# Attention core of a macaron block: q products moved ahead of Y, B's passes one chunk earlier, X's steps spread over chunks 4 to 8, norms' limit at chunk 9, last block's variances two chunks later

## The chip, the cores and the metric

One core of one Trainium2 chip runs the kernel. The metric is device time in microseconds for one execution; the figure before the change is the median of three runs. The engines are TensorE (PE in the profile, its weight loads PEld), VectorE (DVE), ScalarE (ACT), GpSimd (POOL) and SyncE (SP, which only issues DMAs here). Each runs its own instructions strictly in the order in which the program lists them and waits for the others on semaphores.

## What is computed

```python
x = x + 0.5 * ffn(layernorm(x))          # 8 experts, top 2, capacity 512 rows
x = x + attn(layernorm(x))
x = x + 0.5 * ffn(layernorm(x))

def attn(x):                              # x: 8 sequences x 512 tokens x 128, 16 heads of 8
    q, k, v = silu(x @ Wq), l2_norm(silu(x @ Wk)), x @ Wv
    gk = log_sigmoid(x @ Wf1 @ Wf2)
    a = k * -sigmoid(x @ Wgamma) * exp(gk)
    def step(S, qt, kt, vt, at, gkt):     # one token, state S is 8 x 8 per head
        S = S * exp(gkt)[..., None]
        S = S + kt[..., None] * (at @ S + vt)[..., None, :]
        return S, qt @ S
    o = scan(step) * sigmoid(x @ Wog1 @ Wog2)
    return layernorm(o) * norm_w @ Wo
```

All data is fp32. The change touches nothing of what is computed, only when and in which order.

## The kernel before

The program is one launch in three stages, one after another: a feed-forward half with routing, the attention core, and a second feed-forward half. The change lies in `attention_core` alone.

**Blocks and chunks.** The 512 tokens of each sequence are cut into 8 blocks of 64 tokens (`NBK` = 8), and a block into 16 chunks of 4 tokens (`C` = 4, `NCH` = 16). All 8 sequences and 16 heads are worked on together. Inside a chunk, the coupling of its 4 tokens is a small triangular system, which is solved in advance. Four arrays come of it per block: A (from the products a·k), B (from the products q·k), Y (the solution for a, in `YF`, with the chunk's end decay in its last column) and X (the solution for v). From B, X and Y come Z and O (`ZO`), with which outputs are formed.

**Three blocks at once.** Every engine runs the same double loop, `for i in range(-2, NBK)` and in it `for c in range(NCH)`. In turn i, block i is in the recurrence; block j = i + 1 is prepared (A, B, X, Y, ZO); for block b = i + 2 the projections, norms and gates are made. In turns -2 and -1 there is no recurrence yet, and in turn 7 neither j nor b exists. The place of a step is its chunk number c: its instructions stand in each engine's list at that chunk, and whatever they wait for holds everything behind them on that engine. GpSimd alone has no chunk loop; it works through one list per turn.

**The recurrence**, per chunk: `form_E` on VectorE (L1633) multiplies Y by the state; `add_YS` on TensorE adds the head sums into the bank that holds X (the "u pass", att_ps_u, L1081); `new_state` on VectorE multiplies by K_bar (L1649) and reduces into the next state (L1651). Beside it, four chunks late, `form_E2` (L1643) multiplies Z by the state and TensorE collects the outputs (att_ps_o). `add_O` (L1655) comes at chunk 12. All of TensorE's matmuls of the core go through one helper, L1081.

**GpSimd's list in a turn**: `products_a` (a at L1475, decayed k at L1481, a·k at L1484), `start_Y` (decay L1491, Y's first factor L1496), `products_b` (q·k, L1502), `solve_Y` (L1511, L1512), `outputs` for steps 0 and 1 (q times decay L1521, then ZO from Y and from X at L1531, sums at L1534), `gamma_f` (L1541), `outputs` for steps 2 and 3, and `gate_o` (L1547). In `outputs`, GpSimd waits once, ahead of the first ZO product, for Y, for X's copy and for the last spread of B. In the last turn it adds the attention's result to the tokens, three quarters of them (`add_attention`, L1564 and L1566).

**TensorE's passes for block j**: pa13 at chunk 2, pa2 at 3 (they sum a·k over heads), pb2 at 5, pb0 at 6, pb13 at 7 (the same for q·k). Behind each, ScalarE spreads the bank into A or B (`spread_out`, L1314): A at chunk 3, pb2's and pb0's part of B at chunk 7, pb13's at chunk 8. pb2 and pb13 share a bank, so pb13 waits until pb2 is spread. pa13 waits for GpSimd's a·k.

**VectorE's own steps**: X is solved in six operations, three steps of two (`solve_X`, L1620 and L1623), at chunks 5, 6, 7 (two of them) and 8 (two). The norms of block b are limited from below at chunk 7 (L1599) and inverted at chunk 10 (L1602). ScalarE takes the norms' root at chunk 6, with a table load ahead of it, and copies the bank of the next two chunks from the spread X at each even chunk (L1325). `halves` (L1353, L1355) copies X out at chunk 8: twice for the DMA that spreads it over partitions, then once for GpSimd.

**The last turn** forms, on VectorE, the variances of the third quarter's projection (L1800 to L1802 at chunk 6, L1804 to L1807 at chunk 7), its scales at chunks 9 and 10 (L1816 to L1821), and the statistics of the finished tokens (`measure_sums`, L1716): two tiles per chunk from chunk 9 on.

## Time and profile before

| | us |
|---|---|
| median of three runs | 819.88 |
| lowest and highest | 818.74 and 820.22 |
| the profiled execution | 818.47 |
| its span, first to last instruction | 816.7 |
| span before the first L1633 | 259.6 |
| recurrence and its end, to about 589 | 329.4 |
| second feed-forward half | 227.7 |
| mean granted TensorE clock over the span | 0.885 |

Rows of the profile give the start in microseconds from the span's start, the duration, the engine, the line of the program, the operation, what it writes and reads, and in brackets the engine's idle time just before it and who ended it. Engine times in a row with a count (x2) are merged over that many instructions. Blocks are named by their number: block 2 is the recurrence's third block, and its chunks are 0 to 15.

### The profile page before, as it was taken

The numbers are of one execution on the slowest core, as the hardware profiler recorded it, in microseconds if no ns is written. First come the engines' busy times: TensorE is split into PE (matmuls) and PEld (weight loads), VectorE is DVE, ScalarE is ACT, GpSimd is POOL, SyncE is SP. The second block draws the span as 40 slices with busy tenths as digits, with TensorE's granted clock in tenths as the row PEclk, the third lists the DMA queues.
The fourth block names the chain that finished last, engine by engine and source line by source line (L and its number), as shares of the span: only waits on it lengthen the run. The fifth ranks groups of instructions, "written<-read, shape, count | busy, mean of one in ns | idle before, by whom it ended". The sixth has DMA issues, their size and how long they took to land. (4 is left out here: it accounts for less than half of the span.)

```text
span 816.7 us, 9147 instructions
## 1 busy us (share of the span) xinstructions
PE 577.5 (71%) x2735; PEld 405.1 (50%) x2735; DVE 463.4 (57%) x1183; ACT 312.5 (38%) x610; POOL 558.8 (68%) x574
## 2 busy tenths in 40 slices
PE   4606999994476668787787878776790059999950
PEld 3604787773233435454445445554580027777740
DVE  6694212222842587888887888999868512121134
ACT  3512323361357465453645462531150122332620
POOL 1777777456368969798887989845225777776562
PEclk9999999997666699999998999999965569999985
DMA  9923545731404040405040413220121134556517
GB/s 311 405 73 116 167 129 162 209 104 40 101 0 116 0 101 16 116 1 116 1 116 8 109 31 86 53 64 1 28 76 35 51 112 140 155 150 191 147 36 209
DMA packets 79120, 83.35 MB, mean 102 GB/s; under 512 B 7540, under 2 KB 67619, under 8 KB 76000
## 3 DMA queue, kind: packets, MB, share of 16 engines
q1 hardware_dynamic: 70880, 66.49, 29.5%
q0 software_dynamic: 8192, 16.29, 5.9%
q8 instruction: 22, 0.36, 0.2%
q14 instruction: 26, 0.21, 0.1%
HBM read 53.90 MB, written 29.36 MB: 102 GB/s over the span
## 5 line engine op out<-in xcount | busy, mean ns | idle before, releaser
L1081 PE MATMUL att_ps_u<-att_Y_S,constants 128*128 128x256 f32 x256 | 94.4, 452 | 67.1 <-DVE att_Y_S L1633 65.8
L1081 PEld LDWEIGHTS att_ps_u<-att_Y_S,constants 128*128 128x128 f32 x256 | 41.8, 201 | 128.5 <-DVE att_Y_S L1633 125.0
L310 POOL DMA_INDIRECT dispatched_rows<-xnT,second_slot x64 | 62.3, 974 | 40.8 <-DVE second_slot L707 21.6
L319 POOL DMA_INDIRECT expert_outputs<-first_y,first_put_rows x64 | 63.7, 995 | 36.3 <-DVE first_y L807 19.4
L310 POOL DMA_INDIRECT dispatched_rows<-xnT,first_slot x64 | 62.4, 975 | 36.4 <-issue 18.9
L319 POOL DMA_INDIRECT expert_outputs<-second_y,second_put_rows x64 | 63.7, 995 | 32.5 <-issue 17.6
L1649 DVE TENSOR_TENSOR att_Y_S<-att_ps_u,att_K_bar 128x256 f32<-128x256 f32 x128 | 54.1, 422 | 51.2 <-PE att_ps_u L1081 50.5
L586 ACT ACTIVATE second_hT<-second_bank 128x512 f32<-128x512 f32 x64 | 38.2, 597 | 98.7 <-PE second_bank L448 98.7
L1081 PE MATMUL att_ps_o<-att_Z_S,constants 128*128 128x256 f32 x256 | 75.3, 394 | 0.0
L586 ACT ACTIVATE first_hT<-first_bank 128x512 f32<-128x512 f32 x64 | 38.2, 597 | 79.5 <-PE first_bank L448 79.5
L1651 DVE TENSOR_REDUCE att_ps_states<-att_Y_S 128x64 f32<-128x320 f32 x128 | 63.4, 495 | 4.4
L1633 DVE TENSOR_TENSOR att_Y_S<-att_Y_and_decay,att_ps_states 128x320 f32<-128x320 f32 x128 | 62.3, 487 | 5.0
L464 PEld LDWEIGHTS second_bank<-second_w,second_hT 128*128 128x128 f32 x512 | 59.5, 192 | 7.2 <-issue 7.2
L464 PEld LDWEIGHTS first_bank<-first_w,first_hT 128*128 128x128 f32 x512 | 59.5, 192 | 7.2 <-issue 7.2
L807 DVE COPY second_y<-second_bank 128x512 f32<-128x512 f32 x16 | 11.1, 692 | 91.2 <-PE second_bank L464 91.2
L807 DVE COPY first_y<-first_bank 128x512 f32<-128x512 f32 x16 | 11.1, 692 | 90.6 <-PE first_bank L464 90.6
L448 PE MATMUL first_bank<-first_xT,first_w 128*128 128x512 f32 x128 | 59.1, 606 | 2.8 <-issue 2.8
L464 PE MATMUL second_bank<-second_w,second_hT 128*128 128x128 f32 x512 | 59.6, 275 | 0.0
L464 PE MATMUL first_bank<-first_w,first_hT 128*128 128x128 f32 x512 | 59.6, 275 | 0.0
L448 PE MATMUL second_bank<-second_xT,second_w 128*128 128x512 f32 x128 | 58.3, 599 | 0.0
L1325 ACT ACTIVATE att_ps_u<-att_X_spread 128x512 f32<-128x512 f32 x64 | 38.9, 609 | 42.7 <-DVE att_Y_S L1649 42.0
L1081 PEld LDWEIGHTS att_ps_o<-att_Z_S,constants 128*128 128x128 f32 x256 | 50.7, 199 | 7.9 <-DVE att_Z_S L1643 0.2
(320 smaller groups left out, 1248.6 us busy)
## 6 DMA issues: line engine op xcount, KB each, us to landing
att_X_spread<-spread_columns SPq DMA_DIRECT2D x16, 1024.0 KB, 6.9
first_w<-in_L_ffn_w SPq DMA_DIRECT2D x32, 256.0 KB, 3.4
second_w<-in_L_ffn_w SPq DMA_DIRECT2D x32, 256.0 KB, 3.3
xnT<-expert_outputs SPq DMA_DIRECT2D x12, 512.0 KB, 6.9
dispatched_rows<-first_expert_rows SPq DMA_DIRECT2D x4, 1024.0 KB, 8.9
expert_outputs<-first_expert_rows SPq DMA_DIRECT2D x4, 1024.0 KB, 15.2
first_expert_rows<-dispatched_rows SPq DMA_DIRECT2D x16, 256.0 KB, 4.0
second_expert_rows<-dispatched_rows SPq DMA_DIRECT2D x16, 256.0 KB, 4.0
```

The lines of the kernel that those rows point to most:

```text
L310: nc.gpsimd.indirect_dma_start(out=g.xe_dram, out_offset=bass.IndirectOffsetOnAxis(ap=R.slot[:, k, t:t + 1], axis=0), in_=xn[:, t, :], in_ ...
L319: nc.gpsimd.indirect_dma_start(out=g.y_dram, out_offset=bass.IndirectOffsetOnAxis(ap=put[:, n:n + 1], axis=0), in_=y[:, u, j, :], in_offse ...
L448: nc.tensor.matmul(ps_h[f][:, :], w1s[:, r % 4, f * P:(f + 1) * P], xT[:, u, :], start=True, stop=True).then_inc(up_done, 1)
L464: ins = nc.tensor.matmul(ps_y[u][:, j * P:(j + 1) * P], hT[:, u, f, j * P:(j + 1) * P], w2s[:, r % 4, f, :], start=(f == 0), stop=(f == NF ...
L586: nc.scalar.activation(hT[:, r % 2, f, :], ps_h[f][:, :], ACT.Gelu_apprx_tanh).then_inc(h_ready, 1)
L807: V.tensor_copy(y[:, r % NY, :, :], ps_y[r % 2][:, :].rearrange("p (j d) -> p j d", j=NJ)).then_inc(y_ready, 1)
L1081: return nc.tensor.matmul(out, w, x, start=start, stop=stop, skip_group_check=not (start and stop))
L1325: nc.scalar.activation(pc[m % 2][:, :, :, :], Xs[:, h, :, :, lo:lo + 2 * C], ACT.Copy).then_inc(x_in, 1)
L1633: V.tensor_tensor(Es[:, :, :, :], chunk(YF[:, i % 2], c, C + 1), states(n, C + 1), ALU.mult).then_inc(E_ready, 1)
L1649: V.tensor_tensor(Es[:, :, :, 0:C], u, chunk(Kbar[:, i % 2], c, C), ALU.mult).then_inc(R_ready, 1)
L1651: V.tensor_reduce(S[:, (n + 1) % SLOTS], Es[:, :, :, :], AX, ALU.add).then_inc(state, 1)
```

## The change

On GpSimd, `products_b` moves ahead of `start_Y`, and the wait for X's copy moves behind the first ZO product. TensorE's pb2, pb0 and pb13 go from chunks 5, 6, 7 to 4, 5, 6, and ScalarE's spreads of them from 7 and 8 to 6 and 7. ScalarE's copy of the end decay goes from chunk 4 to 7, behind the last spread. In `halves`, X is copied for GpSimd before it is copied for the DMA. On VectorE, X's first five operations take one chunk each, from chunk 4 on (chunk 8 keeps two), and the norms' limit goes from chunk 7 to 9. In the last turn the third quarter's variances and scales go from chunks 6, 7 and 9, 10 to 8, 9 and 10, 11, with ScalarE's root between them at 9; the first four tiles' statistics go to chunks 6 and 7, and two tiles more are measured behind the loop.

```diff
@@ TensorE @@
+                        if c == 4:
+                            pb2_pass(j)
                         if c == 5:
-                            pb2_pass(j)
+                            pb0_pass(j)
                         if c == 6:
-                            pb0_pass(j)
-                        if c == 7:
                             pb13_pass(j)
@@ ScalarE @@
             def halves(j):
                 act.wait_ge(X_solved, j + 1)
+                wait(act, ZO_ready, j)
+                nc.scalar.activation(flat(X[:, :, :]), p2[0][:, :], ACT.Copy).then_inc(X_copied, 1)
                 for h in range(2):
...
-                wait(act, ZO_ready, j)
-                nc.scalar.activation(flat(X[:, :, :]), p2[0][:, :], ACT.Copy).then_inc(X_copied, 1)
...
-                        if c == 4:
-                            act.wait_ge(decay_done, j + 1)
-                            nc.scalar.activation(YF[:, j % 2, :, C:C + 1], decay[:, j % 2, :, C - 1:C], ACT.Copy).then_inc(end_decay_ready, 1)
...
-                        if c == 7:
+                        if c == 6:
                             act.wait_ge(pass2, pass2_count(j, "pb2"))
...
-                        if c == 8:
+                        if c == 7:
                             act.wait_ge(pass2, pass2_count(j, "pb13"))
                             spread_out(B, p2[1], 0, 1)
                             spread_out(B, p2[1], 3 * GR, 3).then_inc(act2, 1)
+                            act.wait_ge(decay_done, j + 1)
+                            nc.scalar.activation(YF[:, j % 2, :, C:C + 1], decay[:, j % 2, :, C - 1:C], ACT.Copy).then_inc(end_decay_ready, 1)
...
-                    if i == NBK - 1 and c == 7:
+                    if i == NBK - 1 and c == 9:
                         output_root(2, slice(2 * NB, 3 * NB))
@@ GpSimd @@
                     pool.wait_ge(Y_solved, j + 1)
-                    pool.wait_ge(X_copied, j + 1)
...
                     for h in range(2):
+                        if (s, h) == (0, 1):
+                            pool.wait_ge(X_copied, j + 1)
...
                     products_a(j, j % 2)
+                    products_b(j, j % 2)
                     start_Y(j, j % 2)
-                    products_b(j, j % 2)
@@ VectorE @@
-                        for s, part in {5: ((0, 0),), 6: ((0, 1),), 7: ((1, 0), (1, 1)), 8: ((2, 0), (2, 1))}.get(c, ()):
+                        for s, part in {4: ((0, 0),), 5: ((0, 1),), 6: ((1, 0),), 7: ((1, 1),), 8: ((2, 0), (2, 1))}.get(c, ()):
...
-                        if c == 7:
+                        if c == 9:
                             inverse_norms(b, 0)
...
-                        if c in (6, 7):
-                            output_variance(2, 3, c - 6)
-                        if c in (9, 10):
-                            output_scales(2, 2, 3, c - 9)
-                        if c >= 9:
-                            measure_sums(0 if c < 13 else 1, range(2 * (c - 9), 2 * (c - 8)) if c < 13 else range(2 * (c - 13), 2 * (c - 12)))
+                        if c in (8, 9):
+                            output_variance(2, 3, c - 8)
+                        if c in (10, 11):
+                            output_scales(2, 2, 3, c - 10)
+                        if c in (6, 7, 12, 13):
+                            m = (6, 7, 12, 13).index(c)
+                            measure_sums(0, range(2 * m, 2 * m + 2))
+                        if c >= 14:
+                            measure_sums(1, range(2 * (c - 14), 2 * (c - 13)))
...
-            measure_sums(1, (6, 7))
+            measure_sums(1, range(4, NB))
             measure_sums(2, range(NB))
-            dve.wait_ge(x_measured, 9)
+            dve.wait_ge(x_measured, 8)
```

## Rows read from the trace of the kernel before

**Rows 1.** Timeline, VectorE, a regular chunk of block 3.
```profile
386.99 0.49 DVE L1633 TENSOR_TENSOR att_Y_S<-att_Y_and_decay,att_ps_states 128x320 f32<-128x320 f32 x1
...
388.26 0.42 DVE L1649 TENSOR_TENSOR att_Y_S<-att_ps_u,att_K_bar 128x256 f32<-128x256 f32 x1 [0.46 <-PE att_ps_u L1081]
...
389.25 0.49 DVE L1633 TENSOR_TENSOR att_Y_S<-att_Y_and_decay,att_ps_states 128x320 f32<-128x320 f32 x1
```

**Rows 2.** Stages of TensorE: length, busy (count), clock, DMA, GB/s; blocks 1-6, 1, 3.
```profile
308.30:540.70 232.40, 180.83 (x644) 0.96 0.26 62
308.30:348.60 40.30, 31.12 (x107) 0.92 0.25 60
387.00:424.30 37.30, 28.66 (x107) 1.00 0.27 64
```

**Rows 3.** Timeline, GpSimd, block 2.
```profile
348.83 1.28 POOL L1475 TENSOR_TENSOR att_a<-att_k,att_sig_gamma 128x512 f32<-128x512 f32 x1
...
367.19 1.27 POOL L1521 TENSOR_TENSOR att_q<-att_q,att_decay 128x512 f32<-128x512 f32 x1
371.38 1.27 POOL L1531 TENSOR_TENSOR att_ZO<-att_Y_and_decay,att_B 128x512 f32<-128x512 f32 x1 [2.92 <-ACT att_B L1314]
...
387.25 1.26 POOL L1475 TENSOR_TENSOR att_a<-att_k,att_sig_gamma 128x512 f32<-128x512 f32 x1
```

**Rows 4.** Line L1531: idle time of GpSimd before it, whole span (us, times).
```profile
  ACT att_B L1314: 27.5, 8
```

**Rows 5.** Waits, 259.6 to 581.8: total us, times, longest.
```profile
POOL att_ZO L1531 <- ACT att_B L1314: 26.1, 7, 6.8
```

**Rows 6.** Timeline, TensorE, block 1, chunk 2's end (pa13).
```profile
316.06 1.11 PE L1081 MATMUL att_ps_stage<-att_a_k,constants 128*128 128x384 f32 x4 [1.57 <-POOL att_a_k L1484]
```

**Rows 7.** Timeline, VectorE, chunk 3 of blocks 1 and 4.
```profile
317.63 0.42 DVE L1649 TENSOR_TENSOR att_Y_S<-att_ps_u,att_K_bar 128x256 f32<-128x256 f32 x1 [1.73 <-PE att_ps_u L1081]
...
433.46 0.42 DVE L1649 TENSOR_TENSOR att_Y_S<-att_ps_u,att_K_bar 128x256 f32<-128x256 f32 x1 [1.51 <-PE att_ps_u L1081]
```

**Rows 8.** Timeline, ScalarE, block 2, chunk 6: bank copy and pb2's spread.
```profile
361.69 0.60 ACT L1325 ACTIVATE att_ps_u<-att_X_spread 128x512 f32<-128x512 f32 x1 [1.85 <-DVE att_Y_S L1649]
...
363.72 0.62 ACT L1314 ACTIVATE att_B<-att_ps_stage 128x256 f32<-128x256 f32 x1
```

**Rows 9.** Timeline, VectorE, chunk 7 of blocks 2 and 4.
```profile
364.49 0.49 DVE L1633 TENSOR_TENSOR att_Y_S<-att_Y_and_decay,att_ps_states 128x320 f32<-128x320 f32 x1
...
366.49 0.41 DVE L1649 TENSOR_TENSOR att_Y_S<-att_ps_u,att_K_bar 128x256 f32<-128x256 f32 x1
...
442.15 0.49 DVE L1633 TENSOR_TENSOR att_Y_S<-att_Y_and_decay,att_ps_states 128x320 f32<-128x320 f32 x1
...
444.04 0.41 DVE L1649 TENSOR_TENSOR att_Y_S<-att_ps_u,att_K_bar 128x256 f32<-128x256 f32 x1
```

**Rows 10.** Timeline, TensorE, block 2, pb13 in chunk 7.
```profile
366.00 1.03 PE L1081 MATMUL att_ps_stage<-att_q_k,constants 128*128 128x384 f32 x4
```

**Rows 11.** Timeline, ScalarE, block 2, the three spreads of A.
```profile
356.18 1.78 ACT L1314 ACTIVATE att_A<-att_ps_stage 128x384 f32<-128x384 f32 x3 [1.42 <-PE att_ps_stage L1081]
```

**Rows 12.** Line L1599: duration least/median/most in ns, first and last start.
```profile
L1599 DVE TENSOR_SCALAR att_k_norm<-att_k_norm x8: 184/444/614, 226.5 to 481.9; 128x64 f32<-128x64 f32 x8
```

**Rows 13.** Timeline, VectorE, block 7, chunks 6, 7 and 11.
```profile
556.44 1.87 DVE L1802 TENSOR_TENSOR output_scales<-output_statistics 128x8 f32<-128x8 f32 x1
...
560.07 0.67 DVE L1804 TENSOR_TENSOR output_scales<-output_scales 128x8 f32<-128x8 f32 x1
...
570.80 0.48 DVE L1716 BATCH_NORM_STATS2 statistics<-x_tokens 128x6 f32<-128x128 f32 x2
```

**Rows 14.** Timeline, GpSimd, block 7, adding the attention's result.
```profile
556.37 1.92 POOL L1564 TENSOR_TENSOR xnT<-xnT,output_scales 128x1024 f32<-128x1024 f32 x1
...
570.84 2.35 POOL L1566 TENSOR_TENSOR x_tokens<-x_tokens,xnT 128x1024 f32<-128x1024 f32 x1
```

**Rows 15.** Stages: length, busy (count) of PE, PEld, DVE, ACT, POOL; clock, DMA, GB/s.
```profile
331.80:335.20 3.40, 3.08 (x6) 2.14 (x7) 2.35 (x7) 1.01 (x3) 2.22 (x2) 0.50 0.44 120
```

## The prediction

> **What bounds the kernel now.** I read the table of stages first, then one regular chunk on VectorE, then GpSimd's own order, then the idle times and who ended them. The change touches only the attention core, 259.6 to 589 us of the span; the routed feed-forward halves around it follow it in series and keep their durations, so whatever moves the end of the core moves the end of the kernel.
>
> The core is a recurrence of 128 chunks, and a chunk is a closed ring: L1633 on VectorE, the u pass on TensorE, L1649, L1651, next L1633. Undisturbed it takes 389.25 - 386.99 = 2.26 us, with L1649 1.27 us after L1633 and 0.46 us of VectorE's time free in front of it [rows 1]. Sixteen such chunks are 36.3 us. Block 3, at full clock throughout, takes 37.3; block 1, at a mean clock of 0.92, takes 40.3 [rows 2]. From 308.3 to 540.7, blocks 1 to 6 take 232.4 us, 14.6 more than 96 bare chunks. The question for every edit is which of these 14.6, and of what lies in block 0 and block 7, it reaches.
>
> GpSimd runs a second ring, once per block: L1475 at 348.83, again at 387.25, 38.42 us, and in that time its only idle spell is 2.92 us ahead of the first ZO product, waiting for ScalarE's last spread of B [rows 3]. Its work alone is therefore 35.5 us, less than sixteen chunks. The same wait sums to 27.5 us over 8 blocks [rows 4], 26.1 of it inside the recurrence and 6.8 in one place (block 0) [rows 5]: the missing 1.4 is in the run-up. The two rings lean on each other: when GpSimd is late, TensorE's in-order queue stands at pa13 and the u pass behind it is held. In block 1 TensorE waited 1.57 us for the a_k product, and VectorE sat 1.73 us ahead of L1649 instead of 0.46, so 1.27 us were lost; in block 4 it sat 1.51, so 1.05 [rows 1, 6, 7].
>
> **The change part by part.** *q products ahead of Y, B one chunk sooner.* L1502's products no longer stand behind the decay and Y work, and pb2, pb0, pb13 go to chunks 4, 5, 6. B's last spread then falls in chunk 7 instead of behind the X copies of chunk 8. L1521 ended at 367.19 + 1.27 = 368.46, 19.8 us into block 2 [rows 3]. With pb13 in chunk 6 I expect the spread to end about 18 us into a block, so the first ZO product finds B there. The second, which reads X, still waits for chunk 8's X and its copy, 20.6 us by my count, so 0 to 0.8 us of the 2.92 remain. GpSimd's ring falls to about 36.3 us or less and is no longer late; the two holds at chunk 3 go: -2.3, between -2.3 and 0. In the run-up the 1.4 us of GpSimd's wait go in the same way, and block 0 is held at chunk 3 by GpSimd, so it takes the gain. But block 0 runs at low clock, where passes take twice as long and the moved pb0 and pb13 get in the way of the u pass: I give back 0.4. Together -1.0 (-1.4 to 0.4).
>
> *pb13 in chunk 6 waits for ScalarE.* It overwrites the bank that the spread of pb2 reads. On ScalarE that spread stands behind the bank copy, the table load and the norm root: 361.69 to 363.72 + 0.62 = 364.34 [rows 8]. TensorE is in order, and the next u pass is due when L1633 of chunk 7 ends, 364.49 + 0.49 = 364.98 [rows 9]; pb13 takes 1.03 us as recorded, about 0.85 until the queue is free [rows 10]. 364.34 + 0.85 = 365.19, so the u pass of chunk 7 is held by 0.2 us: +1.2 over six blocks, between 0 and 0.5 each. pb2 and pb0 in chunks 4 and 5 stand behind the norm passes, but end before the next u pass is due.
>
> *X one step per chunk, norms at chunk 9.* Chunk 7 now holds two X operations and L1599; in block 2 L1649 comes 366.49 - 364.49 = 2.00 us after L1633, 0.73 late, in block 4 444.04 - 442.15 = 1.89, 0.62 late [rows 9]. Six blocks at the mean of the two, 0.67, are 4.0. One X operation of at most 0.56 us fits the free 0.46 but for a tenth, as it does in chunks 5 and 6 now. So -4.0. X's first step in chunk 4 must find all of A: its three spreads end at 356.18 + 1.78 = 357.96, and VectorE reaches the step about 0.5 us after that [rows 11]. No wait, with a thin margin. L1599 lands in chunk 9. It took 184 ns at least and 614 at most [rows 12]; the long ones end with a GpSimd operation each time. In chunk 9 GpSimd is in ZO products of 1.27 us. The operation after X's arrival ends at about the time that L1599 starts, so L1599 gets in there and I give 0.1 us in each of five blocks: +0.5, between 0 and 1.0 each (1.27 less the 0.26 of slack that a 0.2 us operation has). Chunk 7, pb13 and norms together: -4.0 + 1.2 + 0.5 = -2.3.
>
> What the trace shows here has a rule beside it. The Trainium skill, "GPSIMD Engine Reference", section "Key points", says that GpSimd shares its SBUF interfaces with VectorE and contends with instructions in a 2-port mode or with two SBUF inputs. By that rule alone the later place would be the worse one, since GpSimd used to be idle there; it would put the time where the second rival below has it.
>
> *ScalarE's decay copy at chunk 7 and X copied before its halves.* The copy (0.4 us) is read a block later. The halves come 0.6 us later, but the solved X comes 0.7 sooner, and the bank copy that needs them is six chunks away. Nothing.
>
> *Last block.* In its chunk 6 L1802, a 128x8 operation on SBUF alone, took 1.87 us and ended when GpSimd's L1564 did, at 558.3 [rows 13, 14]. After the change chunk 6 does two statistics (0.48 us) once the first sums are there, when that same L1564 starts, 556.4: L1649 at 556.9 instead of 558.3, -1.4. I take it that statistics are not held by GpSimd as L1802 is: two of them took their 0.48 from 570.80 on, beside an operation of GpSimd that ran from 570.84 for 2.35 [rows 13, 14]. In chunk 7 L1804 took 0.67, again to the end of a GpSimd operation [rows 13]; statistics there save 0.5. Chunks 8 and 9 then take the variances with GpSimd idle: 0.1 late instead of 0.5 for chunk 9, and chunk 10 the scales. GpSimd's last sums start with the scales' end, now in chunk 11, but the block is earlier by then, so at the same moment. Two more statistics go behind the loop (0.4 us) beside TensorE's last collects, which end later. Together -2.4 (-3.0 to -1.0).
>
> *TensorE's clock.* Between 331.8 and 335.2 the granted clock was 0.50 (1.2 of 2.4 GHz), right after chunks 7 and 8 of block 1 with TensorE idle behind pb13 [rows 15]. Block 1 has two such spells: 40.3 - 37.3 - 1.27 = 1.7, so 0.9 us each and 1.0 with what the following chunk loses. Over blocks 1 to 6 the mean clock is 0.96 [rows 2], so half clock for (1 - 0.96) x 2 x 232.4 = 18.6 us, five or six spells; I take six. The change takes idle time out of chunk 3 but empties chunks 7 and 8 of TensorE's B passes, so that for 4.6 us only the u and collect passes are left. I keep five spells: -1.0, between -6 and +6.
>
> **Sum.** -1.0 - 2.3 - 2.3 - 2.4 - 1.0 = -9.0. The profiled execution took 818.47 (span 816.7 and 1.8 around it), 1.4 under the median of the runs, 819.88. So 809.5 for it and 810.9 for the median.
>
> **Rivals.** (1) *Low clock takes the gain back.* The empty chunks 7 and 8 bring a spell in chunks 9 and 10 of nearly every block, where the gamma and f passes double. Nine to eleven spells instead of five: +4 to +6, so 815 to 817. For it: spells do start there in blocks 1 and 4 now. Against: block 3 has chunks 8 and 12 as empty now and kept full clock. (2) *Norms behind ZO products.* 0.5 to 1.0 each in six blocks where I have 0.1: +3 to +5, so 814 to 816. For it: L1599's long cases. Against: GpSimd's phase is fixed by X's copy. (3) *It doesn't reach the ring*: ZO waits for X nearly as long as for B, GpSimd stays late and the holds at chunk 3 remain: +3, 814. (4) *Slower than before*, by the clock alone: its place is chunks 7 to 13, its price 1.0 us a spell; it decides from 5 + 9 = 14 spells in blocks 1 to 6, over two in every block. Then 820 to 823. (5) *Spells vanish*, since the blocks are denser: -4 to -5, 806 to 807.
>
> **How the numbers follow.** Forecast (808 to 813) 0.52; rival 1 0.16; rival 2 0.10; rival 3 0.05; rival 4 0.03; rival 5 0.14. Range 805.5 to 816: it takes in rivals 2, 3 and 5 and half of 1. A measurement of this kernel can tell about 0.2% (1.6 us). Faster by more than that: 0.95, all but rival 4 and a sliver of the worst of 1; same 0.02; slower 0.03.
>
> **What the profile of the changed kernel would show.** GpSimd's idle time ahead of L1531 near 5 us in sum instead of 27.5, and put down to X's copy rather than to B. Chunk 3 at 2.27 us in blocks 1 to 6. Chunk 7 near 2.5 us with the u pass behind pb13; chunk 9 below 2.5. L1802 at 0.2 us in the last block and its chunk 6 at 2.8. The clock of blocks 1 to 6 between 0.92 and 1.00. The prediction is wrong if chunk 4 shows VectorE waiting for A, if pb13 holds the u pass by over 0.5, or if the clock falls twice in every block.

## The result, and the profile of the kernel after

| | before | after | predicted |
|---|---|---|---|
| median, us | 820.01 (6 runs) | 807.2 (6 runs, 806.15 to 809.64) | 810.9, range 805.5 to 816.0 |
| ratio to before | | 0.985, 95% interval 0.983 to 0.987 | 0.989 |
| the profiled execution, us | 818.47 | 806.15 | 809.5 |
| its span, us | 816.7 | 804.3 | |
| from the first L1474/L1475 to the start of block 1 | 75.14 | 74.18 | -1.0 |
| blocks 1 to 6 | 232.41 | 223.40 | -5.6 |
| block 7 | 41.11 | 38.10 | -2.4 |
| end of the recurrence to the end | 234.86 | 234.96 | 0 |

A block is counted from its first L1633 to that of the next one. The four stages differ by -0.96, -9.01, -3.01 and +0.10 us; the work ahead of the attention core was 0.57 us longer in this execution. That makes -12.3, where the prediction had -9.0. The measured median lies inside the range. Blocks 1 to 6 gave 3.4 more than predicted and block 7 0.6 more; 0.7 went the other way outside the change.

The stages of TensorE in the kernel after; columns as in [rows 2]: blocks 1 to 6, block 1, block 3.

```profile
307.89:531.29 223.40, 174.73 (x644) 0.98 0.27 64
307.89:344.66 36.77, 28.63 (x107) 1.00 0.27 65
381.45:419.34 37.89, 30.06 (x107) 0.95 0.26 63
```

Block 1 has dropped from 40.3 to 36.8 us. Block 3 was at full clock throughout before, as was block 6, and took 37.3; now it has a spell of low clock and takes 37.9. Only two such spells are left in blocks 1 to 6. One of them, and below it the stretch ahead of it (busy time of PE, PEld, DVE, ACT, POOL; clock):

```profile
412.10:415.50 3.40, 3.40 (x7) 1.95 (x7) 2.36 (x6) 0.02 (x1) 3.16 (x5) 0.50 1.01 241
408.60:412.10 3.50, 1.84 (x11) 1.40 (x11) 3.40 (x9) 0.45 (x1) 3.42 (x4) 0.99 0.37 80
```

GpSimd's timeline for block 3, from one L1474 (before: L1475) to the next, answers [rows 3]:

```profile
380.40 1.27 POOL L1474 TENSOR_TENSOR att_a<-att_k,att_sig_gamma 128x512 f32<-128x512 f32 x1
...
398.79 1.28 POOL L1520 TENSOR_TENSOR att_q<-att_q,att_decay 128x512 f32<-128x512 f32 x1
400.15 1.28 POOL L1531 TENSOR_TENSOR att_ZO<-att_Y_and_decay,att_B 128x512 f32<-128x512 f32 x1
402.00 1.26 POOL L1531 TENSOR_TENSOR att_ZO<-att_X,att_B 128x512 f32<-128x512 f32 x1 [0.57 <-ACT att_X L1351]
403.23 1.10 POOL L1531 TENSOR_TENSOR att_output_term<-att_Y_and_decay,att_B 128x384 f32<-128x384 f32 x1
...
407.83 1.27 POOL L1541 TENSOR_TENSOR att_sig_gamma<-att_sig_gamma,att_forget 128x512 f32<-128x512 f32 x1 [0.65 <-ACT att_forget L1307]
...
417.20 1.27 POOL L1474 TENSOR_TENSOR att_a<-att_k,att_sig_gamma 128x512 f32<-128x512 f32 x1
```

The first ZO product starts behind L1520 without a gap, where it stood 2.92 us before. The second waits 0.57 us for X's copy; it starts 20.54 us behind block 3's start at 381.46 (the prediction had 20.6). GpSimd's period is 36.80 us, against 38.42 in [rows 3]. L1474 starts 1.06 us before its block, against 0.2 to 1.6 us after it in the kernel before. Idle time of GpSimd ahead of L1531 over the whole span, which answers [rows 4]:

```profile
  ACT att_X L1351: 7.7, 7
  ACT att_B L1314: 0.9, 2
  POOL att_q L1520: 0.7, 1
```

It is 9.3 us instead of 27.5, and most of it is X's copy, as predicted (in size 5 was predicted).

VectorE: chunk 3 of block 1 (first two lines), then chunk 7 and chunk 9 of block 3. They answer [rows 7], [rows 9] and [rows 12].

```profile
314.69 0.49 DVE L1633 TENSOR_TENSOR att_Y_S<-att_Y_and_decay,att_ps_states 128x320 f32<-128x320 f32 x1
...
315.97 0.42 DVE L1649 TENSOR_TENSOR att_Y_S<-att_ps_u,att_K_bar 128x256 f32<-128x256 f32 x1 [0.46 <-PE att_ps_u L1081]
...
397.32 0.49 DVE L1633 TENSOR_TENSOR att_Y_S<-att_Y_and_decay,att_ps_states 128x320 f32<-128x320 f32 x1
...
398.83 0.42 DVE L1649 TENSOR_TENSOR att_Y_S<-att_ps_u,att_K_bar 128x256 f32<-128x256 f32 x1 [0.35 <-PE att_ps_u L1081]
...
402.18 0.49 DVE L1633 TENSOR_TENSOR att_Y_S<-att_Y_and_decay,att_ps_states 128x320 f32<-128x320 f32 x1
402.59 0.41 DVE L1643 TENSOR_TENSOR att_Z_S<-att_ZO,att_ps_states 128x256 f32<-128x256 f32 x1
402.92 0.40 DVE L1599 TENSOR_SCALAR att_k_norm<-att_k_norm 128x64 f32<-128x64 f32 x1
403.46 0.42 DVE L1649 TENSOR_TENSOR att_Y_S<-att_ps_u,att_K_bar 128x256 f32<-128x256 f32 x1
```

In chunk 3 the idle time ahead of L1649 is back at 0.46, the figure of a regular chunk [rows 1]; it was 1.73. In chunk 7 L1649 comes 1.51 us after L1633, 0.24 more than the regular 1.27, and its releaser is the u pass. In chunk 9 it comes 1.28 us after: L1599 took 0.40, but ended before the u pass did. The wait of chunk 7 has its cause in ScalarE and TensorE (chunk 6 to 7 of block 3):

```profile
394.53 0.60 ACT L1325 ACTIVATE att_ps_u<-att_X_spread 128x512 f32<-128x512 f32 x1 [2.17 <-DVE att_Y_S L1649]
395.15 1.28 ACT L1307 ACT_TABLE_LOAD   x1
396.44 0.22 ACT L1307 ACTIVATE att_k_norm<-att_ps_stage 128x64 f32<-128x64 f32 x1
396.56 1.56 ACT L1314 ACTIVATE att_B<-att_ps_stage 128x256 f32<-128x256 f32 x2
```

```profile
397.23 1.13 PE L1081 MATMUL att_ps_stage<-att_q_k,constants 128*128 128x384 f32 x4 [0.50 <-ACT att_B L1314]
398.20 0.60 PE L1081 MATMUL att_ps_u<-att_Y_S,constants 128*128 128x256 f32 x2
```

pb13 starts when pb2's spread has ended, at 397.2, and the u pass stands behind it until 398.20. Last, block 7, chunks 6 to 8, VectorE and below it GpSimd, which answers [rows 13, 14]:

```profile
547.04 0.49 DVE L1716 BATCH_NORM_STATS2 statistics<-x_tokens 128x6 f32<-128x128 f32 x2 [0.46 <-POOL x_tokens L1566]
547.44 0.41 DVE L1649 TENSOR_TENSOR att_Y_S<-att_ps_u,att_K_bar 128x256 f32<-128x256 f32 x1
...
551.42 0.17 DVE L1803 TENSOR_TENSOR output_scales<-output_statistics 128x8 f32<-128x8 f32 x1
...
551.58 0.17 DVE L1805 TENSOR_TENSOR output_scales<-output_statistics 128x8 f32<-128x8 f32 x1
```

```profile
546.96 1.90 POOL L1564 TENSOR_TENSOR xnT<-xnT,output_scales 128x1024 f32<-128x1024 f32 x1
548.94 2.35 POOL L1566 TENSOR_TENSOR x_tokens<-x_tokens,xnT 128x1024 f32<-128x1024 f32 x1
```

The statistics take their 0.49 us right beside an operation of GpSimd, and the variances' first operations take 0.17, since GpSimd is idle by then (its last one ended at 551.29). L1805 is L1802 of the kernel before, which took 1.87 there.

### The profile page after: what moved, and what is told of

It reads as the page before. It is cut to its first block and busy times, and to the rows that moved or that the text cites. A ratio compares the mean times of both kernels' runs of the same rounds, so it can differ in the third digit from the quotient of the medians.

```text
span 804.3 us, 9139 instructions
## 1 busy us (share of the span) xinstructions
PE 568.4 (71%) x2735; PEld 397.0 (49%) x2735; DVE 461.1 (57%) x1183; ACT 310.9 (39%) x610; POOL 559.2 (70%) x574
## 5 line engine op out<-in xcount | busy, mean ns | idle before, releaser
L1081 PE MATMUL att_ps_u<-att_Y_S,constants 128*128 128x256 f32 x256 | 91.8, 441 | 64.1 <-DVE att_Y_S L1633 63.1
L1081 PEld LDWEIGHTS att_ps_u<-att_Y_S,constants 128*128 128x128 f32 x256 | 40.0, 195 | 127.0 <-DVE att_Y_S L1633 124.7
L1649 DVE TENSOR_TENSOR att_Y_S<-att_ps_u,att_K_bar 128x256 f32<-128x256 f32 x128 | 54.2, 423 | 43.4 <-PE att_ps_u L1081 41.1
L1081 PE MATMUL att_ps_o<-att_Z_S,constants 128*128 128x256 f32 x256 | 72.8, 383 | 0.0
L1633 DVE TENSOR_TENSOR att_Y_S<-att_Y_and_decay,att_ps_states 128x320 f32<-128x320 f32 x128 | 62.3, 487 | 5.0
L1325 ACT ACTIVATE att_ps_u<-att_X_spread 128x512 f32<-128x512 f32 x64 | 39.1, 612 | 38.7 <-DVE att_Y_S L1649 37.9
L1643 DVE TENSOR_TENSOR att_Z_S<-att_ZO,att_ps_states 128x256 f32<-128x256 f32 x128 | 52.8, 414 | 0.0
```

Of the source, the lines that this page charges most:

```text
L1081: return nc.tensor.matmul(out, w, x, start=start, stop=stop, skip_group_check=not (start and stop))
L1325: nc.scalar.activation(pc[m % 2][:, :, :, :], Xs[:, h, :, :, lo:lo + 2 * C], ACT.Copy).then_inc(x_in, 1)
L1633: V.tensor_tensor(Es[:, :, :, :], chunk(YF[:, i % 2], c, C + 1), states(n, C + 1), ALU.mult).then_inc(E_ready, 1)
L1643: V.tensor_tensor(E2[:, h, :, :, lo:lo + C], chunk(ZO[:, i % 3, 0], c, C), states(n, C), ALU.mult).then_inc(E2_ready, 1)
L1649: V.tensor_tensor(Es[:, :, :, 0:C], u, chunk(Kbar[:, i % 2], c, C), ALU.mult).then_inc(R_ready, 1)
```

## The experiments

Times of chunks below are the distances of successive L1633 in the trace. A regular chunk is 2.27 us. "Spell" stands for a stretch of 3.4 us at a granted clock of 0.50; one of 6.8 us counts as two. This table sums up what the traces show of blocks 1 to 6; the experiments follow one by one.

| kernel | blocks 1 to 6 | chunk 3, blocks 1 to 6 | chunk 7, blocks 1 to 6 | spells |
|---|---|---|---|---|
| before | 232.41 | 3.54 2.27 2.27 3.32 2.27 2.59 | 2.87 2.98 3.04 2.86 2.98 2.90 | 6 |
| before, with columns | 232.17 | 3.53 3.20 3.34 3.35 3.33 3.31 | 2.86 3.09 3.05 2.88 3.05 2.90 | 2 |
| after, B's part undone | 225.75 | 3.00 3.20 3.31 3.31 3.31 3.32 | 2.27, block 6 2.58 | 0 |
| after, X and norms undone | 229.40 | 2.27, block 6 2.59 | 2.78 3.01 2.90 3.69 3.69 2.90 | 4 |
| after | 223.40 | 2.27, block 6 2.60 | 2.50, block 6 2.60 | 2 |
| after, with columns | 221.35 | 2.27, block 6 2.59 | 2.50, block 6 2.60 | 0 |
| after, spread first and columns | 220.25 | 2.27, block 6 2.59 | 2.27, block 6 2.60 | 0 |

**B's part undone.** From the changed kernel, the q products, TensorE's passes, the spreads, X's copy and GpSimd's wait for it go back to where they were. The decay copy stays behind the last spread and so goes to chunk 8, not back to 4. X's steps, the norms and the last block stay. The order on GpSimd and the passes on TensorE:

```diff
-                        if c == 4:
+                        if c == 5:
                             pb2_pass(j)
-                        if c == 5:
+                        if c == 6:
                             pb0_pass(j)
-                        if c == 6:
+                        if c == 7:
                             pb13_pass(j)
...
                     products_a(j, j % 2)
-                    products_b(j, j % 2)
                     start_Y(j, j % 2)
+                    products_b(j, j % 2)
```

> The changed kernel with the B part undone: the q products behind Y again, pb2, pb0, pb13 at chunks 5, 6, 7, their spreads at 7 and 8, X copied after its halves, GpSimd's one wait for both. X's steps, norms and last turn stay as changed. Theory (GpSimd's ring bounds the blocks as soon as B is late): GpSimd's idle time ahead of ZO is back at about 2.9 us a block, its ring comes to 37.5 us or more against 36.8, holds at chunk 3 come back in some of blocks 1 to 6, and blocks 1 to 6 take 4 to 6 us longer, the run-up 1.0 longer, and low clock may add up to 4: 5 to 9 us over the changed kernel, 812 to 816. Rival (the gain of blocks 1 to 6 is chunk 7's, GpSimd was merely idle): blocks 1 to 6 stay at 36.6 each, since chunk 7 is even relieved of the u pass behind pb13, and the time is 806 to 808.

Measured: 809.06 us (808.47 to 810.54), ratio to before 0.988 (0.987 to 0.990). That is between the two expectations: 0.3 points of ratio above the change, where the theory had 5 to 9 us and the rival next to nothing. The holds at chunk 3 are back in every block, not in two. TensorE, VectorE and GpSimd, block 3:

```profile
389.70 1.10 PE L1081 MATMUL att_ps_stage<-att_a_k,constants 128*128 128x384 f32 x4 [1.34 <-POOL att_a_k L1483]
```

```profile
391.28 0.42 DVE L1648 TENSOR_TENSOR att_Y_S<-att_ps_u,att_K_bar 128x256 f32<-128x256 f32 x1 [1.51 <-PE att_ps_u L1081]
```

```profile
405.26 1.27 POOL L1530 TENSOR_TENSOR att_ZO<-att_Y_and_decay,att_B 128x512 f32<-128x512 f32 x1 [2.15 <-ACT att_B L1314]
```

GpSimd waits 2.15 us for B, and comes 1.03 to 1.37 us late into blocks 1 to 6. So the mechanism is the one described: B late, then GpSimd late, then pa13, then the u pass. But its price is small. Blocks 2 to 5 settle at 37.50 to 37.60 us, against 36.78 in the changed kernel without a spell: 1.04 us for the hold, less the 0.23 that pb13 no longer costs in chunk 7. Over six blocks that is 225.75 - 221.35 = 4.4 us. In this profile it was half made up for by the clock: no spell fell into blocks 1 to 6, against two in that of the changed kernel. The run-up and block 0, expected to be 1.0 us longer, took 73.72 us against 74.18. Which of the steps undone together makes B late was not separated.

**X's steps and the norms undone.**

```diff
-                        for s, part in {4: ((0, 0),), 5: ((0, 1),), 6: ((1, 0),), 7: ((1, 1),), 8: ((2, 0), (2, 1))}.get(c, ()):
+                        for s, part in {5: ((0, 0),), 6: ((0, 1),), 7: ((1, 0), (1, 1)), 8: ((2, 0), (2, 1))}.get(c, ()):
...
-                        if c == 9:
+                        if c == 7:
                             inverse_norms(b, 0)
```

> The changed kernel with X's steps at chunks 5, 6, 7 (two), 8 and the norms' limit at chunk 7 again; B and the last turn stay as changed. Theory (VectorE's chunk 7 was overfull by 0.7): chunk 7 goes from 2.50 to about 3.0 us in blocks 1 to 6, nothing else moves: +3, about 810. Rival (with B early, the X copy bounds GpSimd, and X's solution ends 0.5 later): GpSimd's ring grows too and holds come back at chunk 3: +5 or more.

Measured: 813.34 us (811.03 to 813.86), ratio 0.992 (0.990 to 0.994), about twice the effect expected. No hold at chunk 3 comes back. Chunk 7 is 2.8 to 3.0 us in four blocks and 3.69 in two. VectorE and GpSimd in one of these:

```profile
440.28 0.43 DVE L1623 TENSOR_TENSOR att_ps_stage<-att_ps_stage,att_solve_term_x 128x256 f32<-128x256 f32 x1
440.62 1.27 DVE L1599 TENSOR_SCALAR att_k_norm<-att_k_norm 128x64 f32<-128x64 f32 x1
441.81 0.41 DVE L1649 TENSOR_TENSOR att_Y_S<-att_ps_u,att_K_bar 128x256 f32<-128x256 f32 x1
```

```profile
440.57 1.27 POOL L1520 TENSOR_TENSOR att_q<-att_q,att_decay 128x512 f32<-128x512 f32 x1
```

L1599, 0.19 us when nothing is in its way, took the whole 1.27 us of GpSimd's operation and ended with it. This is the mechanism of the prediction's second rival, in chunk 7 and not in chunk 9: GpSimd, now earlier, has reached L1520 when VectorE comes to the norms. The Trainium skill, "GPSIMD Engine Reference", section "Key points", names contention of GpSimd with VectorE instructions in a 2-port mode or with two SBUF inputs. The rows show such contention; L1599 has one tensor input, so of the page's two conditions only the mode could apply, and no row shows the mode. They show more than a slowdown, since VectorE's operation lasted until the other one had ended. Chunk 7 makes 3.9 of the 6.0 us that blocks 1 to 6 are longer; the rest is four spells instead of two.

**Only the norms back to chunk 7** (X's steps stay):

```diff
-                        if c == 9:
+                        if c == 7:
                             inverse_norms(b, 0)
```

> The changed kernel with only the norms' limit back at chunk 7, behind one X operation. Theory (L1599 ends with whichever GpSimd operation runs, and in chunk 7 those are 0.65 to 0.84 us long): chunk 7 goes from 2.50 to 2.6 to 2.8 us in blocks 1 to 5, +0.5 to +1.5 in sum, while chunk 9 stays 2.27. Rival (L1599 costs its own 0.2 us wherever it stands): nothing, within 0.3.

Measured: 807.85 us (804.89 to 809.49), ratio 0.985 (0.983 to 0.987), the same as the change within the intervals. Chunk 7 is 3.04 us in block 1, where L1599 took 1.08 beside a GpSimd operation of 1.27, and 2.50 in blocks 2 to 5: with one X operation less, L1599 ends before the u pass that pb13 holds up. So the norms' move by itself was worth 0.5 us in this profile and nothing that the medians show, once X's steps are spread.

**The last block's steps undone.** The variances and scales go back to chunks 6, 7, 9 and 10, ScalarE's root to 7, all statistics to chunk 9 and later.

```diff
-                        if c in (8, 9):
-                            output_variance(2, 3, c - 8)
+                        if c in (6, 7):
+                            output_variance(2, 3, c - 6)
```

> The changed kernel with the last turn as it was: variances at chunks 6 and 7, scales at 9 and 10, statistics from chunk 9 on. Theory (a small VectorE operation on SBUF waits for the end of a 1.9 us GpSimd operation): L1805 takes 1.5 to 1.9 us again, chunk 6 is near 4.2 and block 7 near 41 us: +2.5 to +3. Rival (the gain was the clock's or phase's): the small operations meet GpSimd otherwise and block 7 stays within 1 us of 38.1.

Measured: 809.13 us (808.20 to 812.53), ratio 0.987 (0.986 to 0.989). Block 7 took 41.03 us instead of 38.10: 4.18, 2.77, 2.74 and 2.74 in chunks 6 to 9, where the changed kernel has 2.66, 2.27, 2.34 and 2.27. VectorE and GpSimd in chunk 6:

```profile
549.25 1.87 DVE L1802 TENSOR_TENSOR output_scales<-output_statistics 128x8 f32<-128x8 f32 x1
```

```profile
549.17 1.92 POOL L1564 TENSOR_TENSOR xnT<-xnT,output_scales 128x1024 f32<-128x1024 f32 x1
```

549.25 + 1.87 = 551.12, and 549.17 + 1.92 = 551.09. Of the 2.93 us, 0.40 are chunk 8, whose u pass ran in a spell that began at 553.0. The median rose by less, 1.9 us; the runs of the two kernels scatter by 3.5 and 4.3 us.

**pb2's spread ahead of the norms' root** on ScalarE, in chunk 6, so that pb13 doesn't stand behind a table load:

```diff
+                        if c == 6 and exists(j):
+                            act.wait_ge(pass2, pass2_count(j, "pb2"))
+                            wait(act, ZO_ready, j)
+                            spread_out(B, p2[1], 0, 2).then_inc(act2, 1)
                         if c == 6:
                             wait(act, inv_spread, b)
```

> The changed kernel with one ScalarE instruction moved: in chunk 6 the spread of pb2 goes ahead of the table load and the norms' root. Theory (chunk 7's 2.50 us are pb13's wait for that spread on TensorE): pb13 can run 1.5 us sooner, the u pass of chunk 7 is no longer held, chunk 7 is 2.27 us in blocks 1 to 5 as it is in the kernel with B undone, -1.1 in sum plus what the clock does. Rival (X's operation in chunk 7 makes it 2.50): it stays at 2.50.

Measured: 805.44 us (804.43 to 809.16), ratio 0.984 (0.982 to 0.987). ScalarE, then TensorE:

```profile
393.24 0.60 ACT L1314 ACTIVATE att_B<-att_ps_stage 128x256 f32<-128x256 f32 x1
393.85 1.28 ACT L1307 ACT_TABLE_LOAD   x1
```

```profile
394.74 1.03 PE L1081 MATMUL att_ps_stage<-att_q_k,constants 128*128 128x384 f32 x4
396.04 0.70 PE L1081 MATMUL att_ps_u<-att_Y_S,constants 128*128 128x256 f32 x2 [0.27 <-DVE att_Y_S L1638]
```

pb13 now ends before the u pass is due. Chunk 7 is 2.27 us and undisturbed blocks are 36.55 instead of 36.78. Three spells of 1.1 us each, in chunks 13 and 14 of blocks 3 to 5, hid this in blocks 1 to 6 of this profile (223.51 in sum). So the gain is shown in chunk 7 and not in the median, whose interval overlaps with the change's.

**More columns for TensorE.** In the changed kernel TensorE gets one matmul of 256 columns at chunk 8 and one at chunk 12 (two records each in the trace), into banks that are free there; nothing reads their result.

```diff
+            def fill_clock(bank, b, n, columns=256):
+                pe.wait_ge(act1, act1_count(b, n))
+                mm(bank[:, 0:columns], hs, g.c("collect")[:, 0:columns])
...
+                        if c == 8:
+                            fill_clock(p1[0], b, "norm")
...
                             kinv_pass(b, (2, 3))
+                            if i >= 0:
+                                fill_clock(p1[1], b, "f")
```

> The changed kernel with one 256-column matmul more on TensorE in chunks 8 and 12 of every block that has a block b; its result is written over unread. Theory (low clock follows the stretches in which TensorE has only the u and collect passes, chunks 7 and 8, and chunk 12): no low clock in blocks 1 to 5, each 36.8 us, -2 us against the changed kernel's profile, and runs that differ less than the 3.5 us seen now. Rival (the clock falls for another reason, or the added pass holds the u pass): the spells stay, or every block is 0.2 to 0.4 longer.

Measured: 806.32 us (802.74 to 807.00), ratio 0.984 (0.983 to 0.986). Stage of blocks 1 to 6:

```profile
306.60:527.95 221.35, 176.48 (x664) 1.00 0.27 65
```

The clock is 1.00 throughout, and five blocks take 36.77 or 36.78. So the two spells of the changed kernel cost 223.40 - 221.35 = 2.05 us, 1.0 each; its own blocks without a spell take 36.77 to 36.79 too. But this profiled execution is the fastest of the five. The other four took 805.94 to 807.00 us at a mean clock of 0.902 to 0.903 over the span, against 802.74 at 0.908, so the clock was not kept up in each of them as it was here, and the runs spread by 4.3 us where less than 3.5 had been expected. The median isn't clear of the change's.

**Columns in block 0 only**, five matmuls of 512 columns while TensorE waits for the a·k products of block 1:

```diff
+                if j == 1:
+                    for _ in range(5):
+                        mm(p2[1][:, :], hs, g.c("collect")[:, 0:NB * BT])
                 pe.wait_ge(pa_ready, j + 1)
```

> The changed kernel with five 512-column matmuls on TensorE in block 0, put where it waits 6 us for GpSimd's first a_k products of block 1, into the bank that the next pass writes anyway. Theory (block 0's chunks 4 to 6 take 2.79 to 2.99 us because the clock fell during that wait): full clock there, chunks 4 to 6 at 2.27 and the wait's own pass shorter by 0.9: -2 to -3 us. Rival (it falls there whatever TensorE does, from the load of the run-up): chunks 4 to 6 stay at 2.79, and the time is the changed kernel's within 0.5.

Measured: 807.57 us (807.18 to 813.05), ratio 0.986 (0.984 to 0.988): nothing gained. The theory behind it failed: block 0's chunks 4 to 6 kept their 2.79, 2.79 and 2.99 us. They do vary by themselves: with only the last block's steps undone, so with nothing changed up to there, they took 2.47, 2.27 and 2.27. The profiled execution, the longest of them, shows something else of use: blocks 1 to 6, and a stretch in block 0 that begins 3.0 us after the last of the five matmuls had ended:

```profile
309.28:536.76 227.48, 179.98 (x644) 0.95 0.27 63
276.40:286.60 10.20, 9.70 (x26) 0.50 0.00 0
```

It had a spell in each of blocks 1 to 5 (two in block 5), at chunks 9 and 10, and blocks 1 to 6 took 6.1 us more than those without a spell. That is the prediction's first rival as it was described. It exists in single executions, and is not the usual case: the other four runs took 807.18 to 808.99 us.

**All three together.**

> The three together: pb2's spread first, the columns at chunks 8 and 12, the columns in block 0. Theory: the gains add, -1.1, -2 and -2.5, about 801.5 to 803. Rival (the clock is the same budget for all three): little more than the best of them alone, 804 to 805.

Measured: 803.37 us (802.43 to 803.71), ratio 0.980 (0.979 to 0.982), between the theory's and the rival's numbers. Blocks 1 to 6 take 220.22, without a spell.

**The kernel before with the columns.** By now the clock looked like the mis-sized term, as the two profiles had six spells and two. This kernel has the columns of chunks 8 and 12 and nothing of the change.

> The kernel before, with nothing of the change, and the two matmuls of 256 columns at chunks 8 and 12 whose result is not read. Theory: of the 9.0 us that blocks 1 to 6 lost with the change, about 4 were low clock and 5 were order. Then this kernel takes the clock's part alone: no low-clock stretch in blocks 1 to 6, chunk 7 as before (2.9 us), holds of chunk 3 in the hands of GpSimd's ring, blocks 37.3 to 38.0 each, in sum 225 to 228 instead of 232.4, time 813 to 815. Rival: the low clock is only what a late GpSimd and a full chunk 7 leave behind, and columns do nothing for it here: 818 to 820.

Measured: 819.75 us (818.27 to 821.23, 11 runs), ratio 1.000 (0.999 to 1.001). The rival's number came, but not for its reason. Stages: blocks 1 to 6, and block 3.

```profile
309.61:541.78 232.17, 179.79 (x664) 0.99 0.26 62
387.29:425.71 38.42, 29.51 (x111) 1.00 0.27 62
```

The columns did work on the clock: four of six spells are gone. The time did not move, since the holds at chunk 3 are now in all six blocks (second line of the table above). Block 3 at full clock takes 38.42 us, just GpSimd's period of [rows 3]. GpSimd, then VectorE, in it:

```profile
388.66 1.27 POOL L1483 TENSOR_TENSOR att_a<-att_k,att_sig_gamma 128x512 f32<-128x512 f32 x1
...
411.23 1.27 POOL L1539 TENSOR_TENSOR att_ZO<-att_Y_and_decay,att_B 128x512 f32<-128x512 f32 x1 [2.96 <-ACT att_B L1322]
```

```profile
396.44 0.42 DVE L1657 TENSOR_TENSOR att_Y_S<-att_ps_u,att_K_bar 128x256 f32<-128x256 f32 x1 [1.54 <-PE att_ps_u L1081]
```

This closes a loop that the prediction had as two rings leaning on each other: GpSimd's a and a·k, pa13, the hold at chunk 3, VectorE's chunks 3 to 8 with X's solution, X's copies and B's last spread on ScalarE, GpSimd's ZO, and GpSimd's rest until the next a. It lasts 38.4 us. In the kernel before, the distances of L1475 from block 1 to block 6 are 38.97, 38.42, 38.44, 39.07 and 38.43 us, so also where chunk 3 shows no hold. With B late and X spread (B's part undone) the loop takes 37.60 us; the 0.8 us less are chunk 7's. Chunks 9 to 15 are not in it. A spell there delays the recurrence, and the next hold at chunk 3 is shorter by the same amount. In the kernel before, block 2's spell made chunks 13 and 14 2.70 and 2.98 us, 1.10 more than 2.31 and 2.27; chunk 3 of block 3 was 2.27 instead of the 3.34 without it, 1.07 less.

**Spread first and columns at chunks 8 and 12**, without block 0's matmuls.

> The changed kernel with pb2's spread ahead of the norms' root and the two matmuls of 256 columns at chunks 8 and 12, but without the five matmuls in block 0's wait. Theory: the two gains add in blocks 1 to 6 (36.55 us each, 220.2 in sum, as in the kernel with all three), and block 0's matmuls gave nothing of their own, so the time is 803 to 804.5. Rival: block 0's columns gave the 0.5 us per chunk of its chunks 4 to 6: then block 0 is 1 to 1.5 us longer than with all three, and the time 804.5 to 806.

Measured: 803.52 us (802.36 to 804.73), ratio 0.981 (0.980 to 0.982); blocks 1 to 6 take 220.25. It equals the kernel with all three, so block 0's matmuls do nothing there either. Either of the two beats both the kernel before (by 1.9 to 2.0%) and the changed one. How surely the columns keep the clock up is open, by the four other runs of the kernel with columns alone, and the profiles are few: three variants of the changed kernel with them have no spell in blocks 1 to 6; of the seven profiles of that kernel and its variants without them, six have two to six spells and one (B's part undone) has none.

## Why the prediction was right, and where not

**Run-up and block 0** (-1.0): the number was met, -0.96, but by luck, since no run shows its reason. With B's part undone this stretch took 73.72 us, less than the changed kernel's 74.18. With only the last block's steps undone, where nothing differs up to there, it took 72.33; the low clock of block 0 ended at 280.0 there and at 285.8 in the changed kernel. So one kernel's executions differ here by more than the term.

**Holds at chunk 3** (-2.3): the mechanism was right, down to the start of the second ZO product, and the term was mis-sized. It is where the missing microseconds are. The step that failed is the count: it took the two holds that the trace of before shows, in blocks 1 and 4, at 1.27 and 1.05, and treated the spells and chunk 7's lateness in the other blocks as costs of their own, which add. The kernel before with columns shows that the same loop bounded all blocks, and that spells had merely taken the hold's place. The right sum compares kernels at the same clock. The nearest to that on record is 232.17 - 221.35 = 10.8 us, the two kernels with columns; the first still has two spells. Of that, six holds are 6.1 (the chunk 3s of the table, less 2.27 and in block 6 less 2.59), and chunk 7 is 17.83 - 15.07 = 2.8. Another 1.8 lie in chunks 5 and 6 of blocks 1 and 4, in those two spells. Whether the holds ahead of them bring them on (TensorE idle 1.57 us ahead of pa13 in block 1 [rows 6]) is not shown: with B's part undone there were six holds and no spell. The number for it stood in the prediction: 38.42 a block [rows 3], six times 230.5 of 232.4.

**pb13 behind pb2's spread** (+1.2): right, 0.23 in each of five blocks, 1.15 in sum. Chunk 7 of block 6, where no norms are made, stays at 2.60. The variant with the spread first shows that the cause is ScalarE's order.

**X and norms** (-4.0 + 0.5): chunk 7 without pb13's hold is 2.27 in blocks 1 to 5 and 2.60 in block 6. By the chunk 7s of the table that is 3.7 us less than in the kernel before, where 4.0 was given. The norms in chunk 9 cost nothing where 0.1 a block was given: L1599 took 0.40 and ended with GpSimd's operation at 403.3, just ahead of the u pass. The second rival's price is real (1.27 us, X and norms undone) but falls where the norms stood before.

**Last block** (-2.4): -3.0, in the predicted chunks. 4.18 became 2.66, and 2.78 became 2.27. The 0.6 more are mostly chunk 8: 2.79 us before, when its u pass ran in a spell that began at 560.5, and 2.34 now, without one. The prediction had counted spells in blocks 1 to 6 only. All three kernels with the variances at chunks 6 and 7 have a spell that begins in chunk 7 of block 7, and none of the other nine has one there; that the change removed it is likely, and argued from these twelve profiles alone.

**The clock** (-1.0): wrong in kind. The prediction priced every spell at 1.0 us, in both kernels. In the kernel before, the four spells that the columns took away cost 0.24 us in sum, and the medians of 11 and 15 runs agree within 0.1%. They lay in chunks 9 to 15, outside the loop. The two in chunks 5 and 6, inside it, cost 0.9 each, as priced. In the changed kernel a spell costs 1.0, since no hold is left to absorb it. The change made the kernel sensitive to the clock: the two spells of its profile took back 2.05 of 10.8 us. 10.8 less 2.05, and 0.24 for the spells of before, give the 9.0 measured in blocks 1 to 6, as they must, being differences of the same four sums.

**The rivals.** The third (it doesn't reach the ring) fell: GpSimd's period went from 38.4 to 36.8. The fourth fell. The first and the fifth are two ends of one spread: 0 to 6 spells in blocks 1 to 6 over all profiles of the changed kernel and its variants. The measured median lies in the range, but just below the 808 to 813 of the forecast itself, beside the fifth rival's 806 to 807. At the prediction's own 1.0 us a spell, two spells where it kept five would explain 3 of the 3.7 us between 810.9 and the measured median. That would be the right number for the wrong reason, since the kernel before loses next to nothing by four of its spells. In blocks 1 to 6 the loop gave 10.8 where the prediction had 4.6 (holds 2.3, chunk 7 2.3), and the clock took 1.8 where it was to give 1.0. The two errors, 6.2 and 2.8, partly cancel, and that the forecast came as near as it did is partly luck.

## What to carry to other kernels

When two engines' loops lean on each other, work out the period of the closed loop and compare it with the time of every stage, also of those that show no wait: a delay from elsewhere can stand where the wait would be, and then removing the delay gains nothing, while removing the loop gains more than the visible waits. Compare two kernels at the same clock, and price a spell by asking what slack follows it. A small VectorE operation that GpSimd can hold, as L1599 and L1802 here, should stand where GpSimd is idle or just about to end an operation, and an engine that is made earlier moves that place.

## What the runs showed of the hardware

- VectorE's 128x64 and 128x8 operations on SBUF lasted until the GpSimd operation beside them ended (1.27 and 1.87 us, where they take 0.19 and 0.17 alone), while L1716 took 0.49 for two beside a GpSimd operation, and L1620, L1623 and L1633, which read a PSUM operand, kept their 0.3 to 0.6 us. L1599 and L1716 both have one SBUF input, so the number of inputs does not tell them apart.
- With one matmul of 256 columns more at each of two places of a block, the granted clock of blocks 1 to 6 was 1.00 in the profiled execution, where it had been 0.98, and they cost no time on the path: 36.77 us a block with them and without. Four further runs of that kernel were 3.2 to 4.3 us longer, at a lower mean clock.
- In block 0 the clock was 0.50 from 276.4 for 10.2 us, though five matmuls of 512 columns had been put into TensorE's wait, from 268.94 to 273.39. Why it fell there is open.
